# Diagonal attention: side products in pieces of 64 columns, their banks copied by ScalarE, biases added by GpSimd

## The diff under test

The projection of 384 columns is made as six products of 64 columns, one behind each of the first six steps, and the output product of 128 columns as two. ScalarE copies the projection's bank to SBUF (before, VectorE read it with the add of the biases), and GpSimd adds the biases in SBUF. ScalarE also copies the turned tile. The turn on TensorE comes one step later, the output product some five, and VectorE's sum with the residual seven. VectorE's minimum over the maxima waits for the last maximum of the tile, where it waited for its last exponential; GpSimd now waits for that exponential.

```diff
--- before.py
+++ after.py
@@ -2607,6 +2607,8 @@
             of_q = [slice(3 * i, min(3 * i + 3, 8)) for i in range(3)]
             of_k = [slice(j, 8, 3) for j in range(3)]
             STEPS = 2 * NH
+            PIECE = 64
+            PIECES = 3 * HID // PIECE
             fr = front_E("E2")
             with ExitStack() as st:
                 w = sb(st, "d_w", [P, 3 * HID])
@@ -2635,6 +2637,7 @@
                 ld = loads("phase_loads")
                 tl = range(R)
                 projected = signal("projected", tl)
+                copied = signal("diag_copied", tl)
                 biased = signal("diag_biased", tl)
                 q_spread = signal("diag_q_spread", tl)
                 k_spread = signal("diag_k_spread", tl)
@@ -2656,6 +2659,7 @@
                 made = signal("out_done", tl)
                 added = signal("out_added", tl)
                 w_scaled = signal("diag_weights_scaled", range(1))
+                b_scaled = signal("diag_biases_scaled", range(1))
                 bo_added = signal("diag_bias_added", range(NB))
 
 
@@ -2692,7 +2696,7 @@
                     if n >= 2:
                         kind, at = side[n - 2][0], side[n - 2][1:]
                         if kind == "qkv":
-                            T.wait_ge(*biased(*at))
+                            T.wait_ge(*copied(*at))
                         elif kind == "turn":
                             T.wait_ge(*o_copied(*at))
                         elif kind == "out":
@@ -2739,8 +2743,12 @@
                         T.wait_ge(*ch_dve("F", 1, 2))
                         T.wait_ge(*ch_act("F", 1, 3))
                     bk = pe_side("qkv", t)
-                    T.matmul(bank(bk)[:, 0:3 * HID], chans[:, b, PAD + i * P:PAD + (i + 1) * P], w[:, :],
-                             start=True, stop=True).then_inc(*projected.up(t))
+                    for c in range(0, 3 * HID, PIECE):
+                        last = T.matmul(bank(bk)[:, c:c + PIECE], chans[:, b, PAD + i * P:PAD + (i + 1) * P], w[:, c:c + PIECE],
+                                        start=True, stop=True)
+                        if c + PIECE < 3 * HID:
+                            yield
+                    last.then_inc(*projected.up(t))
                     yield
 
                 def pe_score(t, n):
@@ -2755,14 +2763,19 @@
                     last.then_inc(*scored.up(at))
 
                 def pe_close(t):
-                    for _ in range(10):
+                    for _ in range(11):
                         yield
                     T.wait_ge(*closed(t))
                     T.transpose(bank(pe_side("turn", t))[:, 0:P], ov[:, :], ident[:, :]).then_inc(*o_turned.up(t))
-                    for _ in range(2):
+                    for _ in range(5):
                         yield
                     T.wait_ge(*o_copied(t))
-                    T.matmul(bank(pe_side("out", t))[:, 0:D], oT[:, :], wo[:, :], start=True, stop=True).then_inc(*made.up(t))
+                    bk = pe_side("out", t)
+                    for c in range(0, D, PIECE):
+                        last = T.matmul(bank(bk)[:, c:c + PIECE], oT[:, :], wo[:, c:c + PIECE], start=True, stop=True)
+                        if c + PIECE < D:
+                            yield
+                    last.then_inc(*made.up(t))
                     yield
 
                 def beside(prep, close, score, choose):
@@ -2804,15 +2817,7 @@
                     leave(T)
 
                 def dve_prep(t):
-                    s = t % 2
-                    bk = side_bank("qkv", t)
                     yield
-                    V.wait_ge(*projected(t))
-                    if t >= 1:
-                        V.wait_ge(*k_spread(t - 1))
-                    if t >= 3:
-                        V.wait_ge(*closed(t - 3))
-                    V.tensor_tensor(qkv[:, t % 3, :], bank(bk)[:, 0:3 * HID], bias[:, :, :].rearrange("p n h -> p (n h)"), ALU.add).then_inc(*biased.up(t))
 
                 def dve_score(t, n):
                     at = t * STEPS + n
@@ -2822,7 +2827,7 @@
                 def dve_close(t):
                     s = t % 2
                     yield
-                    V.wait_ge(*summed(t * STEPS + STEPS - 1))
+                    V.wait_ge(*maxed(t * STEPS + STEPS - 1))
                     if t:
                         V.wait_ge(*shifted(t - 1))
                     V.tensor_tensor(mm[:, :], mh[:, s, :, 0], mh[:, s, :, 1], ALU.min).then_inc(*low.up(t))
@@ -2830,11 +2835,7 @@
                         yield
                     V.wait_ge(*weights_added(t))
                     V.reciprocal(den[:, :], den[:, :]).then_inc(*inverted.up(t))
-                    for _ in range(4):
-                        yield
-                    V.wait_ge(*o_turned(t))
-                    V.tensor_copy(oT[:, :], bank(side_bank("turn", t))[:, 0:P]).then_inc(*o_copied.up(t))
-                    for _ in range(2):
+                    for _ in range(12):
                         yield
                     V.wait_ge(*made(t))
                     if t % NT == 0:
@@ -2847,9 +2848,7 @@
                     enter(V)
                     V.wait_ge(*ld.all())
                     V.tensor_scalar(w[:, 0:2 * HID], w[:, 0:2 * HID], SCALE, None, ALU.mult).then_inc(*w_scaled.up(0))
-                    vstep(V.tensor_scalar(bias[:, 0:2, :], bias[:, 0:2, :], SCALE, None, ALU.mult))
-                    for _ in dve_prep(0):
-                        pass
+                    V.tensor_scalar(bias[:, 0:2, :], bias[:, 0:2, :], SCALE, None, ALU.mult).then_inc(*b_scaled.up(0))
                     norm1 = dve_norm("F", res, norm[:, :, :], 1, 1e-5)
                     chooser, chooser_began = fr.dve_choose(0, lambda kind, g=4: side_bank("next", g)), []
 
@@ -2868,6 +2867,12 @@
                     leave(V)
 
                 def act_prep(t):
+                    for _ in range(PIECES):
+                        yield
+                    A.wait_ge(*projected(t))
+                    if t >= 3:
+                        A.wait_ge(*closed(t - 3))
+                    A.copy(qkv[:, t % 3, :], bank(side_bank("qkv", t))[:, 0:3 * HID]).then_inc(*copied.up(t))
                     yield
 
                 def act_score(t, n):
@@ -2885,6 +2890,10 @@
                     A.activation(cf[:, :, :], cf[:, :, :], ACT.Exp)
                     d3 = dg[:, t % 3, :]
                     A.activation(d3, d3, ACT.Exp).then_inc(*weighed.up(t))
+                    for _ in range(9):
+                        yield
+                    A.wait_ge(*o_turned(t))
+                    A.copy(oT[:, :], bank(side_bank("turn", t))[:, 0:P]).then_inc(*o_copied.up(t))
                     yield
 
                 def act():
@@ -2909,6 +2918,9 @@
                 def pool_prep(t):
                     s = t % 2
                     heads = lambda x: x.rearrange("p (h o x) -> p h o x", o=1, x=HD)
+                    G.wait_ge(*copied(t))
+                    x = qkv[:, t % 3, :]
+                    G.tensor_tensor(x, x, bias[:, :, :].rearrange("p n h -> p (n h)"), ALU.add).then_inc(*biased.up(t))
                     G.wait_ge(*biased(t))
                     gstep(G.tensor_copy(part[:, 0, :], qkv[:, t % 3, 0:2 * HID]))
                     gstep(G.tensor_tensor(rest[:, :], qkv[:, t % 3, 0:2 * HID], part[:, 0, :], ALU.subtract))
@@ -2944,6 +2956,7 @@
                     d3 = dg[:, t % 3, :]
                     G.tensor_tensor(d3, d3, mm[:, :], ALU.add).then_inc(*shifted.up(t))
                     G.wait_ge(*weighed(t))
+                    G.wait_ge(*summed(t * STEPS + STEPS - 1))
                     gstep(G.tensor_tensor(cf[:, :, :], cf[:, :, :], sh[:, s, :, :], ALU.mult))
                     G.tensor_tensor(den[:, :], cf[:, :, 0], cf[:, :, 1], ALU.add).then_inc(*weights_added.up(t))
                     G.wait_ge(*inverted(t))
@@ -2961,6 +2974,7 @@
 
                 def pool():
                     enter(G)
+                    G.wait_ge(*b_scaled(0))
                     pool_prep(0)
                     G.wait_ge(*ld.all())
                     pool_bias(0)
```

## What the kernel has to compute

```python
def _L0_attn_b_ref(X_embed, W_q, b_q, W_k, b_k, W_v, b_v, W_o, b_o):
    heads = 16
    n, l, _ = X_embed.shape          # 2, 2048
    hid = W_q.shape[1]               # 128
    d = hid // heads                 # 8
    scale = 1.0 / np.sqrt(hid)
    Q = X_embed @ W_q + b_q
    K = X_embed @ W_k + b_k
    V = X_embed @ W_v + b_v
    Q = (Q * scale).reshape(n, heads, l, d)
    K = (K * scale).reshape(n, heads, l, d)
    V = V.reshape(n, heads, l, d)
    scores = jnp.einsum('neax,nebx->neab', Q, K)
    A = jax.nn.softmax(scores, axis=2)
    diag = jnp.diagonal(A, axis1=2, axis2=3)
    out = diag[..., None] * V
    return out.reshape(n, l, hid) @ W_o + b_o

    ...
    x = x + _L0_attn_b_ref(_layernorm(x, axis=-1), ...)
```

## The kernel as it stood

| | |
|---|---|
| time, median of 3 runs | 4427.06 us (4424.13 to 4427.88) |
| profiled execution, its span | 4429.7 us |
| stage of the change, first to last step | 2400.96 to 3659.8 us |
| busy over the whole span: PE, DVE, ACT, POOL | 3571.8, 3317.4, 2847.9, 971.8 us |
| 2620 to 2660 us (40 us of the stage): PE, DVE, ACT, POOL | 22.09, 38.94, 38.18, 9.66 us |
| granted TensorE clock there | 0.54 of full speed |
| a steady tile, first scores to first scores of the next | 2638.25 to 2676.74 us, 38.49 us |

### Its profile

How to read it: one execution, slowest core, us unless ns; L and a number is a source line. 1 busy time by engine, 2 the same in 40 slices (tenths; PEclk the granted TensorE clock), 3 DMA queues, 4 the chain that set the end, 5 groups by cost and what they waited for, 6 DMA issues and landing times.

```text
span 4429.7 us, 73632 instructions
## 1 busy us (share of the span) xinstructions
PE 3571.8 (81%) x28566; PEld 1826.0 (41%) x28566; DVE 3317.4 (75%) x5155; ACT 2847.9 (64%) x4792; POOL 971.8 (22%) x1447
## 2 busy tenths in 40 slices
PE   6999868999899998999996555555555558899998
PEld 4666512222344445676673111111111115566666
DVE  6777767777311127787886999999999996778887
ACT  3655415556344445666665999999998995566665
POOL 2444422100467630000001231222221210000000
PEclk8999859999999999999997555555555559899999
DMA  1000031331511100000001101111101110000000
GB/s 48 1 1 1 1 72 29 57 58 20 115 31 35 31 20 6 12 6 11 2 2 22 22 17 20 22 22 22 22 17 19 22 20 20 6 12 7 7 2 21
DMA packets 256809, 97.45 MB, mean 22 GB/s; under 512 B 223795, under 2 KB 241854, under 8 KB 256446
## 3 DMA queue, kind: packets, MB, share of 16 engines
q1 hardware_dynamic: 256462, 92.74, 10.5%
HBM read 31.75 MB, written 2.23 MB: 8 GB/s over the span
## 4 chain that ended last, share of the span: by engine, by line
PE 43%; DVE 27%; issue 14%; ACT 3%; DMA 1%; POOL 0%; SPq 0%; DVEq 0%; ACTq 0%; POOLq 0%
DVE d_negmax L2820 12%; PE psum L2351 7%; PE psum L2380 6%; DVE f_m_E L2450 6%; PE psum L2366 6%; PE psum L2055 5%; PE psum L2077 5%; PE psum L1443 3%; DVE wl_negmax L1563 2%; PE psum L1432 2%; DVE f_pT_E L2469 2%; PE psum L1420 2%; ACT d_junk L2878 2%; PE psum L2753 1%; PE psum L2742 1%
## 5 line engine op out<-in xcount | busy, mean ns | idle before, releaser
L2820 DVE TENSOR_REDUCE d_negmax<-psum 128x1 f32<-128x1024 f32 x1024 | 1175.6, 1210 | 52.2 <-PE psum L2753 51.1
L2878 ACT ACTIVATE d_junk<-psum,d_negmax 128x1024 bf16<-128x1024 f32 x1024 | 1138.8, 1114 | 103.7 <-DVE d_negmax L2820 95.9
L2753 PE MATMUL psum<-d_qT,d_kT 64*128 64x512 bf16 x2048 | 607.3, 602 | 547.4 <-ACT d_junk L2878 526.5
L2544 ACT ACTIVATE hidden<-psum,f_nm_E 128x1024 f32<-128x1024 f32 x512 | 566.5, 1113 | 144.6 <-DVE f_nm_E L2453 144.5
L2450 DVE TENSOR_REDUCE f_m_E<-psum 128x1 f32<-128x1024 f32 x512 | 601.7, 1216 | 48.1 <-PE psum L2351 47.0
L2753 PEld LDWEIGHTS psum<-d_qT,d_kT 64*128 64x128 bf16 x2048 | 105.8, 101 | 1050.4 <-ACT d_junk L2878 990.0
L2351 PE MATMUL psum<-f_k_E,f_q_swapped_E 64*128 64x512 f32 x1024 | 528.3, 626 | 6.6 <-ACT hidden L2544 6.6
L2351 PE MATMUL psum<-f_k_E,f_q_E 64*128 64x512 f32 x1024 | 528.0, 625 | 2.9 <-DVE f_v_E L2441 1.9
L2380 PE MATMUL psum<-f_pT_E,f_v_E 128*64 128x128 f32 x8192 | 506.3, 277 | 2.5 <-DVE residual L2480 2.5
L2551 ACT COPY f_pT_E<-psum 128x512 f32<-128x512 f32 x512 | 299.9, 586 | 322.3 <-PE psum L2366 322.3
L2469 DVE COPY f_pT_E<-psum 128x512 f32<-128x512 f32 x512 | 351.3, 686 | 161.4 <-PE psum L2366 152.0
(11 more groups left out here) (330 smaller groups left out, 4539.2 us busy)
## 6 DMA issues: line engine op xcount, KB each, us to landing
moe_gates_on_all<-moe_gate_spill SPq DMA_DIRECT2D x16, 1024.0 KB, 11.8
f_q_swapped_E<-f_q_E SPq DMA_DIRECT2D x64, 128.0 KB, 2.3
moe_w<-in_moe_w SPq DMA_DIRECT2D x15, 256.0 KB, 6.5
out<-residual SPq DMA_DIRECT2D x1, 2048.0 KB, 8.7
residual<-in_hidden_states SPq DMA_DIRECT2D x2, 768.0 KB, 7.9
wl_qT<-wl_q_rows SPq DMA_TRANSPOSE x48, 3.3
residual<-in_hidden_states SPq DMA_DIRECT2D x2, 256.0 KB, 3.3
m_taps<-in_m_conv SPq DMA_DIRECT2D x4, 128.0 KB
```

What stands on the lines that cost most here:

```text
L2544: A.activation(pb[:, u % 2, f * 2 * BANK:(f + 1) * 2 * BANK], two(2 * f), ACT.Exp, bias=nm[:, u % 4:u % 4 + 1], scale=SC, accum_out=rs[:, ...
L2753: last = T.matmul(bank(2 + 2 * (at % 3) + jj), kT[half, s, jb * P:(jb + 1) * P], qT[half, s, hf * BANK:(hf + 1) * BANK], start=True, stop= ...
L2820: V.tensor_reduce(mh[:, t % 2, n // 2, n % 2:n % 2 + 1], two(2 + 2 * (at % 3)), X, ALU.max, negate=True).then_inc(*maxed.up(at))
L2878: A.activation(junk[:, at % 3, :], two(2 + 2 * (at % 3)), ACT.Exp, bias=mh[:, t % 2, n // 2, n % 2:n % 2 + 1], accum_out=sh[:, t % 2, n // ...
```

## Measured

Run time went down by 1.3%.

The changed kernel took 4367.5 us (median of 4 runs, 4358.43 to 4375.16) against 4425.6 us before in the same comparison: 0.9872 of the time, 95% interval 0.9855 to 0.9888, some 58 us less.

The account below looks back on a forecast made before the run. VectorE's maxima, 1.13 us apart, were taken to set the pace. 1.05 + 0.67 - 0.35, about 1.4 us a tile over 31 tiles, gave 43 us, less some 1.5: 4385 us, 8 in 10 between 4372 and 4404.

Parts of the forecast that it names:

- The sum: In the diagonal attention, 1.05 + 0.67 - 0.35 = about 1.4 us gained a tile, over 31 overlapped tiles.
- VectorE's waits for scores (1.05 us a tile): VectorE waits because projection and output product precede score matmuls on TensorE; most of 1.05 us a tile should go.
- A piece costs 0.5 us and fits its step: On TensorE, 64 columns cost an estimated 0.5 us; with a score pair's 0.54, 1.05 of a 1.13 us step.
- Reading the banks costs VectorE 0.67 us a tile: VectorE's bias add and copy of the turned tile take about 0.67 us a tile by distance between starts.
- ScalarE's larger copy: Copying the projection's bank takes ScalarE some 0.45 us; 0.25 to 0.4 us falls on the path.
- The room of about 0.2 us: The ring of three PSUM bank pairs between the engines has only about 0.2 us of slack.
- the smaller copy: ScalarE's copy of the turned tile takes some 0.2 us and puts nothing on the path.
- GpSimd's extra work: GpSimd's added microsecond, for adding the biases, lies well ahead of the next tile.
- the 1.5 predicted: At the exposed start and end of the diagonal attention, some 1.5 us of the gain is lost.

## Looking back

### Why the time fell, and where the prediction was right and wrong

The main cause: TensorE's side products no longer make the scores late, which is worth 1.25 us a tile, and 0.67 us a tile of VectorE's side work went to ScalarE and GpSimd, which is worth 0.52. VectorE sets the pace of this stage, one maximum every 1.13 us, and a steady tile fell from 38.49 to 36.72 us, of which 36.2 are the 32 maxima. The runs split the 1.77 us:

| step, in order | steady tile | stage |
|---|---|---|
| the kernel before | 38.49 us | 1278.5 us |
| projection in six pieces | 37.63 | 1251.4 |
| output product in two, five steps behind the turn and not two | 37.24 | 1240.5 |
| both banks read by ScalarE, biases added by GpSimd | 36.72 | 1226.2 |

The first step holds two smaller moves as well: VectorE's add of the biases comes five steps later, and its minimum over the maxima waits for the last maximum and not for the last exponential; in a steady tile VectorE sat idle before neither, in the kernel before and in that run. In the other order the same parts appear: with both banks read by ScalarE and the output product at its later place, but both products whole, the tile took 37.66 us, 0.83 less than before, and cutting them gave the other 0.94.

**The time.** 4385 us was predicted, with 4372 to 4404 as the range; 4367.5 was measured, 4.5 us below the low end. The direction was right. The sum put the gain at 1.4 us a tile and 42 us in all; a steady tile gave 1.77 us and the stage 52. Two terms make up nearly all of the missing 0.4 us a tile: ScalarE's copy, put at 0.35 and measured at 0.15 (6 us over 31 tiles), and the waits for scores, put at 1.05 and measured at 1.22 (5 us). The medians gained 58 us. The other 6 us were not traced to the edit; without them the time would have been some 4373 us, just inside the range.

**VectorE's waits for scores (1.05 us a tile) would mostly go.** Right: 10.9 us of such waits in 400 us became none. The reason given was that the 1.65 us projection and the 0.80 us output product stand ahead of score matmuls. It was right for the projection: its wait of 0.76 us returned when the products were made whole. For the output product it was incomplete. Its wait of 0.30 us came with its place, right behind the copy it needed, where TensorE stood 0.61 us. The wait returned with the product put back there, and was absent with the same whole product five steps behind the turn, where its length cost 0.08 us at most.

The size of the term was too small. A wait costs 0.08 us more than its length, as the maxima on both sides of it no longer overlap: the 0.76 cost 0.84 and the 0.30 cost 0.38, 1.22 us a tile together, where the sum had counted 1.05. Perfetto Trace Analysis of the Trainium skill, under Optimization Strategy, says that a gap repeating on the engine that should be saturated can mean too few buffers for the next tile. Here the same gap repeated each tile, and with the number of PSUM banks unchanged it went away with the length and place of the work ahead of it.

**A piece costs 0.5 us and fits its step.** The size was off, 0.62 us, as the estimate carried the line through the two longer products (128 and 384 columns) on to 64; a shared step takes 1.16 us and not 1.05. It did no harm: the overrun is 0.03 a step, and VectorE did not wait behind six in a row. Pieces of 128 columns, at 1.27 us a step, lost 0.27 us a tile.

**Reading the banks costs VectorE 0.67 us a tile.** Right: with both reads put back the timeline shows 0.47 and 0.20. The tile grew by 0.52, as ScalarE's copies went away at the same time.

**ScalarE's larger copy puts 0.25 to 0.4 us on the path, 0.35 in the sum.** This is the step that failed. The copy cost 0.15 us a tile, some 5 us in all and not 11. The copy delays ScalarE by 0.36 us and not by 0.45. The room of about 0.2 us that the prediction gave the three pairs of banks was right at this place, 0.36 - 0.15 = 0.21; but the sum took 0.35, where the prediction's own 0.45 less 0.2 is 0.25. The idea that ScalarE has little room was right too: a second copy at that place cost 0.40 us a tile, though ScalarE, with exponentials down to 1.09 us apart, has over a microsecond a tile to spare in total. Of the smaller copy nothing was put on the path; it delays the next exponential by 0.15 us, and no maximum behind it starts more than 0.01 us late.

ScalarE: Activation LUTs of the Trainium skill, under Table sets: the hidden batching unit, says that cheap functions such as copy stand in every table set. The trace agrees: exponential, copy and exponential follow each other with 0.36 us for the copy and no load between. The same page, under What ACT_TABLE_LOAD costs, gives 186 ns + 0.833 ns a column for an activation without a pointer operand, and 93 ns of overlap; for 384 columns that is an estimate of 506 ns long and 413 apart, where the trace has 485 and 360.

**GpSimd's extra work is off the path.** Right between tiles: its add takes 0.99 us, and GpSimd has laid out the q and k rows by 2667.8 us, where the next tile's first scores start at 2686.7. At the start of the stage it shows: first projection to first scores took 17.05 us against 14.23 before, 2.8 more for the add, ScalarE's copy and the pieces in a row. With the projection in pieces and the bank read by VectorE it took 15.40, so the pieces make 1.2 of the 2.8. The end became 1.0 us shorter (last scores to next stage 7.76 against 8.71): VectorE's minimum had waited 1.27 us there for the last exponential, and no longer does. Net 1.9 us, near the 1.5 predicted.

With the waits at 1.22, the reads at 0.67 and the copy at 0.15, the sum is 1.74 us a tile, against 1.77 measured; 31 tiles at 1.77 less 1.9 us are 53 us, and the stage gave 52.2. Outside the stage the kernel varied by 20 us between profiles with none of it changed, so the remaining 6 us of the medians cannot be laid to the edit.

### What to carry to other kernels

Where one engine has to run without a gap, ask of every piece of side work on its feeders two things: whether it fits the time left in one step, and whether what it waits for was ready a step before. Work moved to a neighbour in the ring (the engines that hand the same few banks round) costs little up to the ring's room at that place and its full length beyond it, whatever the neighbour's idle share over the tile says: here some 0.2 us of a 0.36 us copy cost nothing, and a second such copy cost 0.40. A place where the pacing engine has side work of its own should have more room; that is argued and not shown, as no run moved the copy. Count instructions by the distance between starts and not by duration, and count a wait at its length plus the overlap it destroys.

### What the runs showed of the hardware that was not expected

- A float32 product of 64 columns with 128 x 128 weights held TensorE 0.62 us, one of 128 columns 0.73, one of 384 columns 1.58, in stretches whose granted clock was 0.50 of full speed (the lower level, 1.2 GHz). The step from 128 to 64 saves 0.11 us where 384 to 128 saves 0.21 per 64 columns. Two weight loads of 0.31 us each stand in every piece (mean of the group of loads, after), and 2 x 0.31 is just what the smallest product took; that the loads are its floor fits this and was not tested.
- The part of the kernel outside the stage took 3130.9, 3136.1, 3139.2, 3140.3, 3144.3, 3145.5 and 3151.2 us in seven profiled kernels that are the same there. Against that, the stage's own time told differences of 7 us apart that the medians (3.7 us) hardly showed.
- The maximum right behind VectorE's reciprocal took 1.16 us, and the next started 1.08 us after it, where the others are 1.20 to 1.23 us long and mostly 1.13 apart; it is so in all seven profiles, and its cause stays open.
